# Mixture-of-experts tail on one core: index lists converted once, gathered rows in four buffers, the b2 sum placed behind the output

## The chip, the cores and the metric

One Trainium2 chip, one of its cores. The time is the device time of one execution of the whole program, in microseconds (us), as a median of several runs; beside it stands one execution that the hardware profiler recorded, whose trace is read below. Engines are named as the profile names them: PE is TensorE's matmuls and PEld its weight loads, DVE is VectorE, ACT ScalarE, POOL GpSimd, SP SyncE. POOL also issues the gathers and scatters (indirect DMAs).

## The reference

8 sequences of 512 tokens with 256 columns go through a sparse cross-attention, a self-attention, and then a feed-forward part with 8 experts, each token to one of them. The change touches the last part alone:

```python
hn2 = _layernorm(x, ln2_g, ln2_b).reshape(-1, h)
logits = hn2 @ gate_w + gate_b
idx = jnp.argmax(logits, axis=-1)
mid = jax.nn.relu(jnp.einsum('th,ehf->etf', hn2, w1) + b1[:, None, :])   # 8 experts, 256 -> 1024
y = jnp.einsum('etf,efh->eth', mid, w2) + b2[:, None, :]                 # 1024 -> 256
moe = y[idx, jnp.arange(hn2.shape[0])]
return x + moe.reshape(b, s, h)
```

The kernel computes each token for its own expert only.

## The kernel before

The program has two blocks that run one after the other. The first (lines up to about 1420) is the attention, with an order of work written out by hand; it leaves in DRAM one row of 512 numbers per token, `rows_d`: the normalized token and the residual. The second block (from line 1442) is the experts, and the change is in it alone.

The second block first sorts. DVE finds each token's expert from the logits, counts, and lays the 4096 tokens out in at most 39 tiles of 128 slots (`ETILES`), each tile for one expert. The tiles form two runs: even tiles walk through one half of the sorted list and odd tiles through the other, so that consecutive tiles of the same parity mostly have the same expert. The records go to `rec` (lines 1521 to 1528 and 1558): for each slot and tile the token, the row of the weights (`wix`), and the expert (`ex`). If a tile has the expert of the tile two before, its weight index lies out of bounds and the weight gather moves nothing, so the weights stay in place. PE finds the tokens by 32 matmuls (line 1640).

Then come the 39 tiles, unrolled, with everything in pairs (`q = n % 2`): rows, both weights, intermediate results, output. Each engine walks through its own list; semaphores tie them together. For tile n:

- PE (`tile`, line 1630): layer 1 of tile n+1 (line 1616, 32 matmul records), turn of tile n+2 (line 1606: two transposes of the gathered rows), layer 2 of tile n (line 1627, 16 records).
- ACT: first half of relu with bias b1 into `mid` (line 1661), then the copy of the turned rows of the next tile with scale and bias (line 1653).
- DVE (`tile`, line 1571): second half of `mid` (line 1577), `resb` = residual + b2 (line 1584; b2 is the last row of the second weights), `gix` (line 1588: the three indices of tile n+2 from float to integer), then `put_out` of tile n-1 (line 1563): `sid` (the scatter's index, float to integer) and `ot` = layer 2 + `resb`.
- POOL (`tile`, line 1705): gather of w1 of tile n+2 (about 1 MB where the expert changes), gather of its rows (256 KB), gather of w2 of tile n+1, scatter of the output of tile n-1.

POOL's rows gather of n+2 waits for `gix`, for the turn of tile n and for `resb` of tile n, since it overwrites the buffer of tile n. `gix` itself stands behind `resb` on DVE, and `resb` waits for the second weights of tile n.

Of the kernel before, what the change touches and what calls it, by code (L numbers as in the profile page):

```python
# [220 lines left out]
W1COLS = KT * FF + FT  # L221
W2COLS = FT * DM + DM
RUNS = SEGS // 2


DCON = {}
# [11 lines left out]
def program(nc, x, ctxT, maskb, wqT, wk, wv, wo, cols, fwq, fwk, fwv, fwo, bo, gate_w, gate_b,  # L238
            w1b, w2b, ident_in, dcon_in, out):
    ctx = ExitStack()  # L240
    with ctx:
        def sb(name, shape, dt=F32):
            return ctx.enter_context(nc.sbuf_tensor(name, shape, dt))
# [157 lines left out]
        def pair(name):  # L401
            return [sem(f"{name}{n}") for n in range(2)]

        gix_ready = pair("gix_ready")
        rows_in, w1_in, w2_in = pair("rows_in"), pair("w1_in"), pair("w2_in")
        turned, turned_out = pair("turned"), pair("turned_out")
        l1_full, l2_full = pair("l1_full"), pair("l2_full")
        mid_act, mid_dve = pair("mid_act"), pair("mid_dve")
# [1030 lines left out]
        at_row = sb("at_row", [P, TILES, P], F32R)  # L1439
        past = sb("past", [P, ETILES, E])  # L1440
        keep = sb("keep", [P, ETILES])
        rec = sb("rec", [P, ETILES, 3])


        gix = sb("gix", [P, 2, 3], U32)
        sid = sb("sid", [P, 2, 1], U32)
        rows = sb("rows", [P, 2, 2 * DM])
        znT2 = sb("znT2", [P, 2, KT, P])
        w1s = sb("w1s", [P, 2, W1COLS])
        w2s = sb("w2s", [P, 2, FT + 1, DM])  # L1450
# [4 lines left out]
        def dc(name):  # L1455
            a, n = DCON[name]
            return dcon[:, a:a + n]
# [18 lines left out]
        def _(dve):  # L1476
# [37 lines left out]
            while step < E:  # L1514
# [2 lines left out]
                c, step = 3 - c, 2 * step  # L1517


            ex, wix = rec[:, :, 2], rec[:, :, 1]  # L1520
            settle(v.tensor_tensor(past[:, :, :], dc("tile").unsqueeze(2).to_broadcast((P, ETILES, E)),
                                   cum[:, c, :].unsqueeze(1).to_broadcast((P, ETILES, E)), ALU.is_ge))
            settle(v.tensor_reduce(ex, past[:, :, :], AX.X, ALU.add))
            v.memset(keep[:, 0:2], 0.0)
            settle(v.tensor_scalar(ex, ex, float(E - 1), None, ALU.min))
            settle(v.tensor_tensor(keep[:, 2:], rec[:, 2:, 2], rec[:, 0:ETILES - 2, 2], ALU.is_equal))
            settle(v.scalar_tensor_tensor(wix, keep[:, :], float(E), ex, ALU.mult, ALU.add))
            settle(v.tensor_scalar(wix, wix, float(P), dc("part"), ALU.mult, ALU.add))
            for q in range(2):
                v.tensor_scalar(gix[:, q, 1:3], rec[:, q, 1:3], 0.0, None, ALU.add).then_inc(gix_ready[q], 1)  # L1530

            settle(v.tensor_tensor(base[:, :], cum[:, c, :], cum[:, 0, :], ALU.subtract))

# [21 lines left out]
            dve.wait_ge(tokens_full, 1)  # L1555
            for run in range(2):
                n = (ETILES + 1 - run) // 2
                ins = v.tensor_scalar(rec[:, run::2, 0], EO[1][:, run * RUNS:run * RUNS + n], float(TOK), None, ALU.add)
            settle(ins)
            for q in range(2):  # L1560
                v.tensor_scalar(gix[:, q, 0:1], rec[:, q, 0:1], 0.0, None, ALU.add).then_inc(gix_ready[q], 1)

            def put_out(j, q):
                dve.wait_ge(l2_full[q], reads(j, 1, 1))
                freed(dve, scattered[q], j, 16)
                v.tensor_scalar(sid[:, q, :], rec[:, bass.ds(2 * j + q, 1), 0], 0.0, None, ALU.add)\
                 .then_inc(ot_ready[q], 1)
                dve.wait_ge(resb_ready[q], reads(j, 1, 1))
                v.tensor_tensor(ot[:, q, :], EO[q][:, 0:DM], resb[:, q, :], ALU.add).then_inc(ot_ready[q], 1)

            def tile(j, q, n):

                dve.wait_ge(l1_full[q], reads(j, 2, 2))
                for f in range(FT // 2, FT):
                    o = EH[2 * q + 1]
                    c0 = (f - FT // 2) * P
                    ins = v.tensor_scalar(mid[:, q, f, :], o[:, c0:c0 + P], w1s[:, q, KT * FF + f:KT * FF + f + 1],  # L1577
                                          0.0, ALU.add, ALU.max)
                ins.then_inc(mid_dve[q], 1)

                dve.wait_ge(rows_in[q], reads(j, 16, 16))
                dve.wait_ge(w2_in[q], reads(j, 16, 16))
                freed(dve, ot_ready[q], j, 2)
                v.tensor_tensor(resb[:, q, :], rows[:, q, DM:2 * DM], w2s[:, q, FT, :], ALU.add)\  # L1584
                 .then_inc(resb_ready[q], 1)
                if n is None or n + 2 < ETILES:
                    dve.wait_ge(w1_in[q], reads(j, 16, 16))
                    v.tensor_scalar(gix[:, q, :], rec[:, bass.ds(2 * j + q + 2, 1), :].rearrange("p a c -> p (a c)"),  # L1588
                                    0.0, None, ALU.add).then_inc(gix_ready[q], 2)
                if n != 0:  # L1590
                    put_out(j - 1 + q, 1 - q)

            tiles(dve, tile)
            put_out((ETILES - 1) // 2, (ETILES - 1) % 2)
# [2 lines left out]
        def _(pe):  # L1597
# [2 lines left out]
            pe.matmul(ob[:, 0:TILES * E], dc("ones"), oh[:, :, :].rearrange("p t e -> p (t e)"))\  # L1600
              .then_inc(count_full, 1)

            def turn(j, q):
                pe.wait_ge(rows_in[q], reads(j, 16, 16))
                for k in range(KT):
                    ins = pe.transpose(ET[q][:, k * P:(k + 1) * P], rows[:, q, k * P:(k + 1) * P], ident[:, :])  # L1606
                ins.then_inc(turned[q], 1)

            def layer1(j, q):
# [11 lines left out]
            def layer2(j, q):  # L1621
                pe.wait_ge(w2_in[q], reads(j, 16, 16))
                pe.wait_ge(mid_act[q], reads(j, 1, 1))
                pe.wait_ge(mid_dve[q], reads(j, 1, 1))
                freed(pe, ot_ready[q], j, 2)
                for f in range(FT):
                    ins = pe.matmul(EO[q][:, 0:DM], mid[:, q, f, :], w2s[:, q, f, :], start=(f == 0), stop=(f == FT - 1))  # L1627
                ins.then_inc(l2_full[q], 1)

            def tile(j, q, n):  # L1630
                if n is None or n + 1 < ETILES:
                    layer1(j + q, 1 - q)
                if n is None or n + 2 < ETILES:
                    turn(j + 1, q)
                layer2(j, q)

            for t in range(TILES):
# [3 lines left out]
                                stop=(t == TILES - 1))  # L1641
            ins.then_inc(tokens_full, 1)
            for q in range(2):
                turn(0, q)
            layer1(0, 0)
            tiles(pe, tile)

# [1 line left out]
        def _(act):  # L1649
# [7 lines left out]
            def tile(j, q, n):  # L1657

                act.wait_ge(l1_full[q], reads(j, 2, 1))
                for f in range(FT // 2):  # L1660
                    ins = act.activation(mid[:, q, f, :], EH[2 * q][:, f * P:(f + 1) * P], ACT.Relu,
                                         bias=w1s[:, q, KT * FF + f:KT * FF + f + 1])
                ins.then_inc(mid_act[q], 1)
                if n is None or 0 < n and n + 1 < ETILES:
                    turned_to(j + q, 1 - q)

            for q in range(2):
# [4 lines left out]
        def _(pool):  # L1672
# [7 lines left out]
            def fetch_rows(j, q):  # L1680

                pool.wait_ge(gix_ready[q], reads(j, 2, 2))
                gather(rows[:, q, :], rows_d, gix[:, q, 0:1], rows_in[q], TOK)

            def fetch_w1(j, q):
                gather(w1s[:, q, :], w1b, gix[:, q, 1:2], w1_in[q], E * P - 1)

            def fetch_w2(j, q):
                gather(w2s[:, q, :, :].rearrange("p f d -> p (f d)"), w2b, gix[:, q, 1:2], w2_in[q], E * P - 1)

            def scatter(j, q):
                pool.wait_ge(ot_ready[q], reads(j, 2, 2))
                freed(pool, scattered[1 - q], j + q, 16)
                pool.sem_inc(p_gate, 1)
                gp.indirect_dma_start(out, bass.IndirectOffsetOnAxis(sid[:, q, 0:1], 0), ot[:, q, :], None,
                                      bounds_check=TOK - 1, oob_is_err=False).then_inc(scattered[q], 16)

            for q in range(2):
                pool.wait_ge(gix_ready[q], 1)
                fetch_w1(0, q)  # L1700
                fetch_w2(0, q)
            for q in range(2):
                fetch_rows(0, q)

            def tile(j, q, n):
                if n is None or n + 2 < ETILES:
                    pool.wait_ge(l1_full[q], reads(j, 2, 2))
                    pool.wait_ge(mid_act[q], reads(j, 1, 1))
                    pool.wait_ge(mid_dve[q], reads(j, 1, 1))
                    pool.wait_ge(gix_ready[q], reads(j + 1, 2, 2))  # L1710
                    fetch_w1(j + 1, q)
                    pool.wait_ge(turned[q], reads(j, 1, 1))
                    pool.wait_ge(resb_ready[q], reads(j, 1, 1))
                    fetch_rows(j + 1, q)
                if n is None or 0 < n < ETILES - 1:
                    pool.wait_ge(l2_full[1 - q], reads(j - 1 + q, 1, 1))
                    fetch_w2(j + q, 1 - q)
                if n != 0:
                    scatter(j - 1 + q, 1 - q)

            tiles(pool, tile)
            scatter((ETILES - 1) // 2, (ETILES - 1) % 2)
            for q in range(2):
                pool.wait_ge(scattered[q], 16 * ((ETILES + 1 - q) // 2))
    return nc
# [47 lines left out]
```

## Time and profile before

| | us |
|---|---|
| median of 3 runs | 1440.71 (1437.48 to 1445.87) |
| the profiled execution | 1438.7 |
| its span, first to last instruction | 1436.9 |
| mean granted TensorE clock in it, as a share of full speed | 0.954 |

| engine | busy us | share of the span |
|---|---|---|
| PE | 1306.4 | 91% |
| PEld | 937.3 | 65% |
| DVE | 941.9 | 66% |
| ACT | 853.5 | 59% |
| POOL | 641.7 | 45% |

The shares are means over the whole program; the experts are the last 377 us of it. In a timeline line the columns are start, duration of the merged group, engine, line, operation, out<-in, count, and in brackets the idle time of that engine before it with what ended it. Ends of matmuls are modelled, so a group of matmuls can seem to reach a little into the next one; from start to start is the safer reading. A wait whose releaser reads "issue" ended with nothing that the profile shows.

### The profile page before, as it was taken

The page shows a single profiled execution, that of the slowest core. Times are in us where ns is not written, and L with a number is a line of the kernel's source. Part 1 is how long each engine was busy: PE and PEld are TensorE (multiplying, and loading weights), DVE is VectorE, ACT ScalarE, POOL GpSimd, SP SyncE. Part 2 cuts the span into 40 slices and gives each one's busy share as a digit, 9 for nine tenths or more (in the row PEclk, how much of TensorE's full clock was granted, in tenths as well). Part 3 has the DMA queues.
Part 4 walks back from the last instruction along what each step waited for, and adds up shares of the span by engine and source line. Part 5 has one row for each costly group of instructions (what it writes and reads, how often), then busy time and mean ns, then how long its engine had stood idle before and what let it go on. Part 6 is the DMA issues. An engine that isn't in the chain of part 4 may idle for free. (4 is left out here: it accounts for less than half of the span.)

```text
span 1436.9 us, 26985 instructions
## 1 busy us (share of the span) xinstructions
PE 1306.4 (91%) x7138; PEld 937.3 (65%) x7138; DVE 941.9 (66%) x6186; ACT 853.5 (59%) x2061; POOL 641.7 (45%) x777
## 2 busy tenths in 40 slices
PE   7868799999999999999999999999845988899897
PEld 5545576666567576566666656655424988789886
DVE  4886988997996997998899799634344222222221
ACT  2334488697787878878879778778721222222221
POOL 2556453555456346356355545510023435455452
PEclk9888899999999999999999999999956999999998
DMA  5210651742553364174184255275114141411321
GB/s 184 80 60 11 160 91 29 177 98 61 136 128 77 87 154 87 68 161 92 37 191 93 58 130 122 62 172 103 43 53 147 46 164 52 157 56 56 106 71 54
DMA packets 103136, 140.55 MB, mean 98 GB/s; under 512 B 36482, under 2 KB 59656, under 8 KB 100936
## 3 DMA queue, kind: packets, MB, share of 16 engines
q1 hardware_dynamic: 86760, 106.51, 31.7%
q0 software_dynamic: 16224, 32.32, 6.9%
q8 instruction: 58, 0.95, 0.3%
q14 instruction: 94, 0.77, 0.2%
HBM read 161.81 MB, written 46.53 MB: 145 GB/s over the span
## 5 line engine op out<-in xcount | busy, mean ns | idle before, releaser
L1015 ACT ACTIVATE pt<-fr 128x512 f32<-128x512 f32 x512 | 277.2, 619 | 25.8 <-PE fr L615 22.7
L1246 DVE CUSTOM_DVE_ANT_0 over<-fr,over 128x256 f32<-128x256 f32 x512 | 198.1, 418 | 87.3 <-ACT over L1025 80.0
L1025 ACT ACTIVATE over<-fr 128x256 f32<-128x256 f32 x512 | 179.2, 391 | 54.2 <-PE fr L615 49.7
L615 PE MATMUL fr<-qs,ks 128*128 128x512 f32 x512 | 189.2, 452 | 3.7 <-DMA qs<-cT 1.3
L615 PE MATMUL fr<-ks,qs 128*128 128x256 f32 x512 | 171.7, 353 | 8.2 <-DVE nmax L1246 4.2
L1360 POOL TENSOR_TENSOR m<-m,e 128x1024 f32<-128x1024 f32 x32 | 75.8, 2369 | 189.8 <-DVE m L1182 189.8
L615 PEld LDWEIGHTS fr<-qs,ks 128*128 128x128 f32 x512 | 87.2, 189 | 86.4 <-issue 50.5
L615 PE MATMUL fr<-kd,qs 128*128 128x256 f32 x512 | 138.6, 285 | 0.0
L816 PE MATMUL ob<-pt,v 128*32 128x512 f32 x1024 | 136.4, 605 | 0.6 <-ACT pt L1015 0.5
L615 PEld LDWEIGHTS fr<-ks,qs 128*128 128x128 f32 x512 | 98.8, 193 | 43.7 <-DVE nmax L1246 24.9
L615 PE MATMUL xs<-M,xnT 128*128 128x512 f32 x256 | 122.7, 602 | 0.2 <-ACT xnT L874 0.2
L615 PE MATMUL xs<-VW,pT 128*128 128x256 f32 x512 | 120.9, 391 | 1.8 <-issue 1.7
L615 PEld LDWEIGHTS xs<-VW,pT 128*128 128x128 f32 x512 | 99.5, 197 | 16.4 <-issue 2.4
L615 PEld LDWEIGHTS fr<-kd,qs 128*128 128x128 f32 x512 | 99.7, 195 | 8.0 <-issue 4.8
L1677 POOL DMA_INDIRECT w1s<-w1b,gix x39 | 40.5, 1040 | 138.6 <-DVE gix L1588 116.4
L1653 ACT ACTIVATE znT<-fr,col 128x128 f32<-128x128 f32 x78 | 31.4, 453 | 106.6 <-PE fr L1606 106.6
L1159 DVE MAX8 lo<-lo 128x8 f32<-128x32 f32 x512 | 90.9, 178 | 0.0
L1153 DVE MAX8 lo<-lo 128x8 f32<-128x32 f32 x512 | 90.9, 178 | 0.0
L1154 DVE MAX8 nh<-nhi 128x8 f32<-128x32 f32 x512 | 90.4, 177 | 0.0
L1160 DVE MAX8 nh<-nhi 128x8 f32<-128x32 f32 x512 | 90.2, 176 | 0.0
L1157 DVE MATCH_REPLACE8 nhi<-nh,nhi 128x32 f32<-128x32 f32 x512 | 89.7, 175 | 0.0
L1156 DVE MATCH_REPLACE8 lo<-lo 128x32 f32<-128x32 f32 x512 | 89.6, 175 | 0.0
(210 smaller groups left out, 2945.4 us busy)
## 6 DMA issues: line engine op xcount, KB each, us to landing
parts_d<-parts SPq DMA_DIRECT2D x32, 512.0 KB, 4.1
ks<-parts_d SPq DMA_DIRECT2D x128, 128.0 KB, 3.9
qs<-parts_d SPq DMA_DIRECT2D x128, 128.0 KB, 4.2
xy_d<-xy SPq DMA_DIRECT2D x32, 256.0 KB, 3.6
kd<-diff_d SPq DMA_DIRECT2D x128, 64.0 KB, 4.2
xyf<-xy_d SPq DMA_DIRECT2D x32, 256.0 KB, 3.7
rows_d<-row SPq DMA_DIRECT2D x32, 256.0 KB, 3.4
diff_d<-diff SPq DMA_DIRECT2D x16, 256.0 KB, 2.3
```

The source lines that it names most:

```text
L615: return pe.matmul(o, l, r, start=first, stop=last)
L816: ins = pe.matmul(ob[VC * h:VC * h + VC, :], v32[:, t, 4 * g + h, :], pt[:, t % 2, h, :], start=(t == 0), stop=(t == NT - 1))
L1015: act.activation(pt[:, t % 2, h, :], fr_bank(b, "st", 16 * g + n)[:, :], ACT.Exp, scale=D ** -0.5)\
L1025: act.activation(over[:, (16 * g + n + 64 * b) % NREL, :], fr_bank(b, "fs", 16 * g + n)[:, S // 2:S], ACT.Relu)\
L1153: v.max(lo17[:, h, 1:9], lv[:, h, :])
L1154: ins = v.max(nh17[:, h, 0:8], nv[:, h, :])
L1156: v.match_replace(lv[:, h, :], lo17[:, h, 1:9], lv[:, h, :], -BIG)
L1157: ins = v.match_replace(nv[:, h, :], nh17[:, h, 0:8], nv[:, h, :], -BIG)
L1159: v.max(lo17[:, h, 9:17], lv[:, h, :])
L1160: ins = v.max(nh17[:, h, 8:16], nv[:, h, :])
L1246: v.tensor_tensor_reduce(rest, fr_bank(b, "fs", 16 * g + n)[:, 0:S // 2], rest, 1.0, -BIG, ALU.add, ALU.max, nmax[:, g % 2, 4 * h + t:4 * ...
L1360: gp.tensor_tensor(m[:, :, :], m[:, :, :], e[:, :, :], ALU.mult).then_inc(em_ready, 1)
```

## The change

`rec`, `gix` and `sid` go. Two lists of unsigned integers for all tiles take their place, `weight_list` and `token_list`, each written once; POOL's gathers and the scatter read a column of them. The rows have four buffers (`NROWS`), with one semaphore each; three are fetched ahead of the first tile, and in tile n the rows of n+3 are fetched, behind waits for the turn and `resb` of tile n-1. On DVE `put_out` of tile n-1 stands ahead of `resb` of tile n. `fetch_w2` gets a wait for `resb` of n-1. The order of PE and of ACT stays.

```diff
+NROWS = 4
...
-        rec = sb("rec", [P, ETILES, 3])
-        gix = sb("gix", [P, 2, 3], U32)
-        sid = sb("sid", [P, 2, 1], U32)
-        rows = sb("rows", [P, 2, 2 * DM])
+        ex = sb("ex", [P, ETILES])
+        wix = sb("wix", [P, ETILES])
+        weight_list = sb("weight_list", [P, ETILES], U32)
+        token_list = sb("token_list", [P, ETILES], U32)
+        rows = sb("rows", [P, NROWS, 2 * DM])
...
-            settle(v.tensor_scalar(wix, wix, float(P), dc("part"), ALU.mult, ALU.add))
-            for q in range(2):
-                v.tensor_scalar(gix[:, q, 1:3], rec[:, q, 1:3], 0.0, None, ALU.add).then_inc(gix_ready[q], 1)
+            v.tensor_scalar(weight_list[:, :], wix[:, :], float(P), dc("part"), ALU.mult, ALU.add)\
+             .then_inc(weights_listed, 1)
...
-                ins = v.tensor_scalar(rec[:, run::2, 0], EO[1][:, run * RUNS:run * RUNS + n], float(TOK), None, ALU.add)
-            settle(ins)
-            for q in range(2):
-                v.tensor_scalar(gix[:, q, 0:1], rec[:, q, 0:1], 0.0, None, ALU.add).then_inc(gix_ready[q], 1)
+                v.tensor_scalar(token_list[:, run::2], EO[1][:, run * RUNS:run * RUNS + n], float(TOK), None, ALU.add)\
+                 .then_inc(tokens_listed, 1)
             def put_out(j, q):
                 dve.wait_ge(l2_full[q], reads(j, 1, 1))
                 freed(dve, scattered[q], j, 16)
-                v.tensor_scalar(sid[:, q, :], rec[:, bass.ds(2 * j + q, 1), 0], 0.0, None, ALU.add)\
-                 .then_inc(ot_ready[q], 1)
                 dve.wait_ge(resb_ready[q], reads(j, 1, 1))
                 v.tensor_tensor(ot[:, q, :], EO[q][:, 0:DM], resb[:, q, :], ALU.add).then_inc(ot_ready[q], 1)
...
                 ins.then_inc(mid_dve[q], 1)
-
-                dve.wait_ge(rows_in[q], reads(j, 16, 16))
-                dve.wait_ge(w2_in[q], reads(j, 16, 16))
-                freed(dve, ot_ready[q], j, 2)
-                v.tensor_tensor(resb[:, q, :], rows[:, q, DM:2 * DM], w2s[:, q, FT, :], ALU.add)\
-                 .then_inc(resb_ready[q], 1)
-                if n is None or n + 2 < ETILES:
-                    dve.wait_ge(w1_in[q], reads(j, 16, 16))
-                    v.tensor_scalar(gix[:, q, :], rec[:, bass.ds(2 * j + q + 2, 1), :].rearrange("p a c -> p (a c)"),
-                                    0.0, None, ALU.add).then_inc(gix_ready[q], 2)
                 if n != 0:
                     put_out(j - 1 + q, 1 - q)
+                dve.wait_ge(rows_in[n % NROWS], 16 * (n // NROWS + 1))
+                dve.wait_ge(w2_in[q], reads(j, 16, 16))
+                freed(dve, ot_ready[q], j, 1)
+                v.tensor_tensor(resb[:, q, :], rows[:, n % NROWS, DM:2 * DM], w2s[:, q, FT, :], ALU.add)\
+                 .then_inc(resb_ready[q], 1)
...
-            def turn(j, q):
-                pe.wait_ge(rows_in[q], reads(j, 16, 16))
+            def turn(n):
+                q, slot_n = n % 2, n % NROWS
+                pe.wait_ge(rows_in[slot_n], 16 * (n // NROWS + 1))
...
-            for q in range(2):
-                pool.wait_ge(gix_ready[q], 1)
-                fetch_w1(0, q)
-                fetch_w2(0, q)
-            for q in range(2):
-                fetch_rows(0, q)
+            pool.wait_ge(weights_listed, 1)
+            for n in range(2):
+                fetch_w1(n)
+                fetch_w2(n)
+            pool.wait_ge(tokens_listed, 2)
+            for n in range(NROWS - 1):
+                fetch_rows(n)
             def tile(j, q, n):
-                if n is None or n + 2 < ETILES:
+                if n + 2 < ETILES:
                     pool.wait_ge(l1_full[q], reads(j, 2, 2))
                     pool.wait_ge(mid_act[q], reads(j, 1, 1))
                     pool.wait_ge(mid_dve[q], reads(j, 1, 1))
-                    pool.wait_ge(gix_ready[q], reads(j + 1, 2, 2))
-                    fetch_w1(j + 1, q)
-                    pool.wait_ge(turned[q], reads(j, 1, 1))
-                    pool.wait_ge(resb_ready[q], reads(j, 1, 1))
-                    fetch_rows(j + 1, q)
-                if n is None or 0 < n < ETILES - 1:
-                    pool.wait_ge(l2_full[1 - q], reads(j - 1 + q, 1, 1))
-                    fetch_w2(j + q, 1 - q)
-                if n != 0:
-                    scatter(j - 1 + q, 1 - q)
+                    fetch_w1(n + 2)
+                if n + NROWS - 1 < ETILES:
+                    if n > 0:
+                        pool.wait_ge(turned[1 - q], (n - 1) // 2 + 1)
+                        pool.wait_ge(resb_ready[1 - q], (n - 1) // 2 + 1)
+                    fetch_rows(n + NROWS - 1)
+                if 0 < n < ETILES - 1:
+                    pool.wait_ge(l2_full[1 - q], (n - 1) // 2 + 1)
+                    pool.wait_ge(resb_ready[1 - q], (n - 1) // 2 + 1)
+                    fetch_w2(n + 1)
+                if n > 0:
+                    scatter(n - 1)
```

## Rows read from the trace of the kernel before

**Rows 1.** Windows by stage (start:end, length, busy by engine, PEclk, DMA, GB/s).

```profile
1097.79:1117.71 19.92, 15.49 (x86) 13.99 (x87) 3.07 (x12) 4.70 (x14) 3.98 (x4) 0.78 0.13 37
1117.71:1417.96 300.25, 274.58 (x1801) 253.08 (x1800) 73.68 (x287) 70.07 (x216) 143.87 (x142) 0.97 0.28 90
```

**Rows 2.** Waits in tiles 2 to 38 (total us, times, longest).

```profile
POOL w1s L1677 <- DVE gix L1588: 104.3, 34, 6.8
...
PE fr L1606 <- DMA rows<-rows_d,gix: 25.4, 16, 3.7
```

**Rows 3.** Timeline of PE: one tile without wait, one with, the last layer 1.

```profile
1117.71 3.73 PE L1616 MATMUL xs<-znT,w1s 128*128 128x128 f32 x32
1121.28 0.38 PE L1606 MATMUL fr<-ident,rows 128*128 128x128 f32 x2
1121.50 3.62 PE L1627 MATMUL ob<-w2s,mid 128*128 128x256 f32 x16
1124.96 3.73 PE L1616 MATMUL fr<-znT,w1s 128*128 128x128 f32 x32
...
1190.40 0.44 PE L1606 MATMUL fr<-ident,rows 128*128 128x128 f32 x2 [3.65 <-DMA rows<-rows_d,gix]
1190.68 5.35 PE L1627 MATMUL ob<-w2s,mid 128*128 128x256 f32 x16
...
1417.96 3.73 PE L1616 MATMUL xs<-znT,w1s 128*128 128x128 f32 x32
```

**Rows 4.** A window of 2 us behind a wait of PE.

```profile
1172.00:1174.00 2.00, 2.00 (x6) 1.64 (x5) 0.50 (x2) 0.00 (x0) 0.00 (x0) 0.50 0.01 5
```

**Rows 5.** Timeline of DVE and POOL in one tile.

```profile
1214.47 1.13 DVE L1577 TENSOR_SCALAR mid<-fr,w1s 128x128 f32<-128x128 f32 x4 [3.09 <-PE fr L1616]
...
1215.84 0.16 DVE L1588 TENSOR_SCALAR gix<-rec 128x3 uint32<-128x3 f32 x1
1217.01 1.03 POOL L1677 DMA_INDIRECT w1s<-w1b,gix  x1 [2.61 <-DVE gix L1588]
1218.35 0.99 POOL L1677 DMA_INDIRECT rows<-rows_d,gix  x1 [0.31 <-issue]
...
1219.65 1.00 POOL L1677 DMA_INDIRECT w2s<-w2b,gix  x1 [0.30 <-DVE ot L1569]
```

**Rows 6.** Issue to landing in the tiles, in this order: w1, w2, rows.

```profile
DMA to landing us min/median/max: 2.1/2.1/6.0
...
DMA to landing us min/median/max: 2.1/2.3/7.6
...
DMA to landing us min/median/max: 3.2/3.4/6.7
```

**Rows 7.** Timeline of DVE in the start: the two pairs of conversions.

```profile
1075.18 0.24 DVE L1530 TENSOR_SCALAR gix<-rec 128x2 uint32<-128x2 f32 x2
...
1093.42 0.21 DVE L1561 TENSOR_SCALAR gix<-rec 128x1 uint32<-128x1 f32 x2
```

**Rows 8.** Timeline of POOL: w1 and w2 in a tile where both load.

```profile
1162.20 1.04 POOL L1677 DMA_INDIRECT w1s<-w1b,gix  x1 [3.26 <-DVE gix L1588]
...
1165.28 0.99 POOL L1677 DMA_INDIRECT w2s<-w2b,gix  x1 [0.74 <-DVE ot L1569]
```

**Rows 9.** Timeline of PE in the start: layer 1 of tile 1, turn of tile 2.

```profile
1104.90 3.74 PE L1616 MATMUL fr<-znT,w1s 128*128 128x128 f32 x32
1112.29 0.44 PE L1606 MATMUL fr<-ident,rows 128*128 128x128 f32 x2 [3.66 <-DMA rows<-rows_d,gix]
```

**Rows 10.** Timeline of POOL and DVE: issues beside DVE's work.

```profile
1078.07 2.33 POOL L1677 DMA_INDIRECT w2s<-w2b,gix  x1 [0.31 <-issue]
...
1255.97 1.00 POOL L1677 DMA_INDIRECT rows<-rows_d,gix  x1 [0.31 <-issue]
1256.21 1.13 DVE L1577 TENSOR_SCALAR mid<-xs,w1s 128x128 f32<-128x128 f32 x4 [2.20 <-PE xs L1616]
```

More of the change, by code:

```diff
@@ L402, in pair @@
             return [sem(f"{name}{n}") for n in range(2)]
-        gix_ready = pair("gix_ready")
-        rows_in, w1_in, w2_in = pair("rows_in"), pair("w1_in"), pair("w2_in")
+        weights_listed, tokens_listed = sem("weights_listed"), sem("tokens_listed")
+        rows_in, w1_in, w2_in = [sem(f"rows_in{n}") for n in range(NROWS)], pair("w1_in"), pair("w2_in")
         turned, turned_out = pair("turned"), pair("turned_out")
@@ L1517, in _ @@
                 c, step = 3 - c, 2 * step
-            ex, wix = rec[:, :, 2], rec[:, :, 1]
             settle(v.tensor_tensor(past[:, :, :], dc("tile").unsqueeze(2).to_broadcast((P, ETILES, E)),
                                    cum[:, c, :].unsqueeze(1).to_broadcast((P, ETILES, E)), ALU.is_ge))
-            settle(v.tensor_reduce(ex, past[:, :, :], AX.X, ALU.add))
+            settle(v.tensor_reduce(ex[:, :], past[:, :, :], AX.X, ALU.add))
             v.memset(keep[:, 0:2], 0.0)
-            settle(v.tensor_scalar(ex, ex, float(E - 1), None, ALU.min))
-            settle(v.tensor_tensor(keep[:, 2:], rec[:, 2:, 2], rec[:, 0:ETILES - 2, 2], ALU.is_equal))
-            settle(v.scalar_tensor_tensor(wix, keep[:, :], float(E), ex, ALU.mult, ALU.add))
-            settle(v.tensor_scalar(wix, wix, float(P), dc("part"), ALU.mult, ALU.add))
-            for q in range(2):
-                v.tensor_scalar(gix[:, q, 1:3], rec[:, q, 1:3], 0.0, None, ALU.add).then_inc(gix_ready[q], 1)
+            settle(v.tensor_scalar(ex[:, :], ex[:, :], float(E - 1), None, ALU.min))
+            settle(v.tensor_tensor(keep[:, 2:], ex[:, 2:], ex[:, 0:ETILES - 2], ALU.is_equal))
+            settle(v.scalar_tensor_tensor(wix[:, :], keep[:, :], float(E), ex[:, :], ALU.mult, ALU.add))
+            v.tensor_scalar(weight_list[:, :], wix[:, :], float(P), dc("part"), ALU.mult, ALU.add)\
+             .then_inc(weights_listed, 1)
             settle(v.tensor_tensor(base[:, :], cum[:, c, :], cum[:, 0, :], ALU.subtract))
@@ L1601, in _ @@
               .then_inc(count_full, 1)
-            def turn(j, q):
-                pe.wait_ge(rows_in[q], reads(j, 16, 16))
+            def turn(n):
+                q, slot_n = n % 2, n % NROWS
+                pe.wait_ge(rows_in[slot_n], 16 * (n // NROWS + 1))
                 for k in range(KT):
-                    ins = pe.transpose(ET[q][:, k * P:(k + 1) * P], rows[:, q, k * P:(k + 1) * P], ident[:, :])
+                    ins = pe.transpose(ET[q][:, k * P:(k + 1) * P], rows[:, slot_n, k * P:(k + 1) * P], ident[:, :])
                 ins.then_inc(turned[q], 1)
@@ L1624, in layer2 @@
                 pe.wait_ge(mid_dve[q], reads(j, 1, 1))
-                freed(pe, ot_ready[q], j, 2)
+                freed(pe, ot_ready[q], j, 1)
                 for f in range(FT):
@@ L1630, in tile @@
             def tile(j, q, n):
-                if n is None or n + 1 < ETILES:
+                if n + 1 < ETILES:
                     layer1(j + q, 1 - q)
-                if n is None or n + 2 < ETILES:
-                    turn(j + 1, q)
+                if n + 2 < ETILES:
+                    turn(n + 2)
                 layer2(j, q)
@@ L1643, in _ @@
             for q in range(2):
-                turn(0, q)
+                turn(q)
             layer1(0, 0)
@@ L1663, in tile @@
                 ins.then_inc(mid_act[q], 1)
-                if n is None or 0 < n and n + 1 < ETILES:
+                if 0 < n < ETILES - 1:
                     turned_to(j + q, 1 - q)
@@ L1678, in gather, with fetch_rows, fetch_w1, fetch_w2 @@
                                       oob_is_err=False).then_inc(signal, 16)
[L1680 to L1692, printed above, removed]
+            def fetch_rows(n):
+                gather(rows[:, n % NROWS, :], rows_d, token_list[:, n:n + 1], rows_in[n % NROWS], TOK)
+            def fetch_w1(n):
+                gather(w1s[:, n % 2, :], w1b, weight_list[:, n:n + 1], w1_in[n % 2], E * P - 1)
+            def fetch_w2(n):
+                gather(w2s[:, n % 2, :, :].rearrange("p f d -> p (f d)"), w2b, weight_list[:, n:n + 1], w2_in[n % 2],
+                       E * P - 1)
+            def scatter(n):
+                j, q = n // 2, n % 2
+                pool.wait_ge(ot_ready[q], j + 1)
                 freed(pool, scattered[1 - q], j + q, 16)
                 pool.sem_inc(p_gate, 1)
-                gp.indirect_dma_start(out, bass.IndirectOffsetOnAxis(sid[:, q, 0:1], 0), ot[:, q, :], None,
+                gp.indirect_dma_start(out, bass.IndirectOffsetOnAxis(token_list[:, n:n + 1], 0), ot[:, q, :], None,
                                       bounds_check=TOK - 1, oob_is_err=False).then_inc(scattered[q], 16)
-            for q in range(2):
-                pool.wait_ge(gix_ready[q], 1)
-                fetch_w1(0, q)
-                fetch_w2(0, q)
-            for q in range(2):
-                fetch_rows(0, q)
+            pool.wait_ge(weights_listed, 1)
[5 more added lines that the diff above has]
+                fetch_rows(n)
             def tile(j, q, n):
-                if n is None or n + 2 < ETILES:
+                if n + 2 < ETILES:
                     pool.wait_ge(l1_full[q], reads(j, 2, 2))
@@ L1709, in tile @@
                     pool.wait_ge(mid_dve[q], reads(j, 1, 1))
-                    pool.wait_ge(gix_ready[q], reads(j + 1, 2, 2))
-                    fetch_w1(j + 1, q)
-                    pool.wait_ge(turned[q], reads(j, 1, 1))
-                    pool.wait_ge(resb_ready[q], reads(j, 1, 1))
-                    fetch_rows(j + 1, q)
-                if n is None or 0 < n < ETILES - 1:
-                    pool.wait_ge(l2_full[1 - q], reads(j - 1 + q, 1, 1))
-                    fetch_w2(j + q, 1 - q)
-                if n != 0:
-                    scatter(j - 1 + q, 1 - q)
+                    fetch_w1(n + 2)
[4 more added lines that the diff above has]
+                    fetch_rows(n + NROWS - 1)
+                if 0 < n < ETILES - 1:
+                    pool.wait_ge(l2_full[1 - q], (n - 1) // 2 + 1)
[3 more added lines that the diff above has]
+                    scatter(n - 1)
             tiles(pool, tile)
-            scatter((ETILES - 1) // 2, (ETILES - 1) % 2)
+            scatter(ETILES - 1)
             for q in range(2):
```

## The prediction

> **What bounds the kernel now.** I read the stages first, then the waits inside the one that the change touches, then the order of instructions in a tile, then the landings. The attention part, up to about 1060 us, is not edited. The experts split into a start (turn of tile 0 to layer 1 of tile 2) and 36 like tiles [rows 1]. The 36 tiles take 300.25 us, 8.34 each; PE is busy 274.58 of them, POOL 143.87 with 142 issues, so 1.01 per issue. No engine but PE is near its limit. PE's only listed wait there is on the gathered rows: 25.4 us in 16 waits; POOL waits 104.3 us for the index copy `gix`, which DVE makes anew for each tile [rows 2].
>
> The order of PE shows the price of that wait [rows 3]. A tile without it runs layer 1 at 1117.71, turn at 1121.28, layer 2 at 1121.50 and the next layer 1 at 1124.96: 3.57 + 0.22 + 3.46 = 7.25 us. A tile with it stands 3.65 us ahead of the turn at 1190.40, and then its layer 2 takes 5.35 us rather than 3.62. The granted clock explains the second part: 0.50 from 1172 to 1174, behind such a wait, so the 1.2 GHz level in place of 2.4 [rows 4]. So a long wait costs its length and about 1.7 us more.
>
> Why the rows come late is in the instructions of a tile [rows 5]. DVE's last `mid` ends at 1215.60; then `resb`, which needs the second weights, then `gix` (ends 1216.00); POOL starts w1's fetch 1.01 later, and the rows' only 0.31 after that is issued, at 1218.35. They take 3.2 to 6.7 us to land [rows 6]. Layer 1 of 3.57 us doesn't cover that; and where a second weight lands late, `resb`, `gix` and the rows all move back with it.
>
> **The change, part by part.**
> 1. Lists converted once. It removes 37 `gix` copies and, in the output, 39 `sid` copies. They cost PE nothing themselves, as DVE is a quarter busy; what goes is the chain w2 landed, `resb`, `gix`, POOL. In the start two pairs of conversions go from the path to the first rows: 0.24 and 0.21 us [rows 7]. The list's own conversion takes the place of an arithmetic write of the same size, so it adds nothing. Gain 0.4.
>
> 2. Rows three ahead in four buffers. I count from X, the end of layer 1 of tile n, in a schedule where PE never waits. DVE's `mid` end at X+1.3, POOL issues w1 of tile n+2 at X+2.3 (the latency of 1.0 above), rows of n+3 at X+3.6, w2 of n+1 at X+4.9, the scatter at X+6.2. Rows of n+3 land by X+10.3 at the slowest landing of 6.7. Their turn is due two layers 1, two layers 2 and one turn more later, plus the third layer 1 left out: 0.22+3.46+3.57+0.22+3.46+3.57 = X+14.5. That leaves 4.2 us at worst, 7.5 at the median of 3.4. The two waits that POOL makes ahead of the rows name tile n-1's turn and `resb`, both done a tile before. So the rows' wait should be gone at every tile.
>
> What is late next? The weights. w1 of n+2 lands at X+2.3+6.0 = X+8.3; its layer 1 is due at X+10.9, so 2.6 us are left. w2 of n+1 lands at X+4.9+7.6 = X+12.5; its layer 2 is due at X+10.9+3.57+0.22 = X+14.7, so 2.2 are left. The 7.6 is the fetch at 1165.28, which had w1's real load of 1162.20 ahead of it in the same queue [rows 8], so both loads together are already in it. No wait is left for PE in that account, and I take zero for it; the other end is in the rivals.
>
> 3. The sum with b2 behind the output. DVE now does `ot` of n-1 (at layer 2's end, X+3.7) and then `resb` of n, by X+4.9. Queued behind the second weights on DVE are then only the `mid` of n+1, whose layer 1 ends at X+7.25. If w2 is later than that, these `mid` wait, and with them w1 of n+3; but layer 2 of n waits for the same w2 anyway, so PE loses nothing beyond that. `fetch_w2` gets a wait on `resb` of n-1, done a tile earlier: nothing. The output no longer stands behind a late w2, which frees POOL's scatter; that is off PE's path.
>
> 4. One gather more in the start. It is third in POOL's queue, behind the two that PE waits for, so it delays only w1 of tile 2, which is asked for some 9 us later: nothing. It brings the rows of tile 2 before their turn.
>
> **The sum.** Start: layer 1 of tile 1 begins at 1104.90 [rows 9]. With no wait, layer 1 of tile 2 begins 3.57 + 0.22 + 3.46 later, at 1112.15, where it began at 1117.71: 5.6 saved, of which 3.66 is the wait at 1112.29 [rows 9]. Tiles 2 to 38: 36 x 7.25 = 261.0 in place of 300.25: 39.2 saved. That agrees with its parts: 25.4 of waits, five layers 2 at the low clock by 1.7 (8.5), and 5.3 in short waits that the modelled matmul ends cover. Conversions: 0.4. Together 45.2. The profiled execution has 1438.7 us (span 1436.9), so 1393.5; the median of the three runs lies 2.0 above that execution, so I name 1395.
>
> **One rule weighed.** POOL's issue of the rows at 1255.97 lies across the start of DVE's four `mid` of 1256.21 and takes 1.00 us, as any other does [rows 10]. The Trainium skill, page "SBUF — State Buffer", section "SBUF: two separate sides", says that GpSimd can't write DMA descriptors while VectorE holds the port pair that the two share, and gives about 620 ns alone against 3100 overlapped. By that rule a step that places DVE's work over POOL's issues could lose more than the whole gain. The row doesn't show it, so the sum stands without it; the mechanism is rival B.
>
> **Rivals.**
> A, the weights become the wait. Eight experts over two runs of tiles, with the first pair loaded in the start, leave six or seven changes of expert. For it: the margins of 2.2 and 2.6 us are thin against landings of 6 to 7.6, and PE, POOL and the loads now come closer together. Against: the slowest landing in the trace had both loads in flight. It decides once w2 lands over 9.8 us after issue. If each of six changes then costs 2 us and a low-clock layer of 1.7, that is 22: 1417; half of them 1406. Chance 0.16.
>
> B, slower: POOL's issue becomes the bound. Each tile needs four issues in order, now 4 x (1.01 + 0.31) = 5.3 of 7.25 us. It decides for a loss from 8.34 / 4 - 0.31 = 1.78 us per issue. One issue of 2.33 stands in the trace, w2 at 1078.07, while DVE passed over large tiles and a load filled the queue [rows 10]. At 2.33 for all, a tile is 10.6 us and the kernel 1438.7 + 36 x 2.2 - 6 = 1512. Against: the tiles' mean of 1.01. Chance 0.03.
>
> C, no change worth naming: the wait that the trace puts on the rows is also ended by something that the edit leaves (a weight at the same moment), so only the start's 6 us are saved: 1433 to 1435. Against: turns read only the rows and the identity, so nothing else is waited for there. Chance 0.03.
>
> **How the numbers follow.** Forecast 0.78: PE back to back, 1395, own range 1387 (a run half a per cent lower) to 1403 (a tile of 7.45 in place of 7.25 adds 7). With half of rival A the range goes to 1408; what lies above holds about 0.14. A measurement here tells about 0.5% from no change. Faster by over that: forecast and A, 0.94; within it: C, 0.03; slower: B, 0.03.
>
> **What would show it.** Right: PE has no wait on the rows after the first turns; layers 1 start 7.25 us apart throughout; no layer 2 over 4 us after tile 1; POOL starts w1 1.0 us after the last `mid`. Wrong: a PE wait that moved to layer 1 or layer 2 beside a w1s or w2s landing (A); POOL issues over 1.3 us in the tiles (B); turns that still wait (C). The forecast falls if a tile that loads no weight takes over 7.5 us.

## The result, and the profile after

| | before | after |
|---|---|---|
| median, us | 1440.36 (1437.48 to 1445.87, 4 runs) | 1390.47 (1388.63 to 1390.89, 4 runs) |
| ratio after / before | | 0.9647, 95% interval 0.9617 to 0.9677 |
| span of the profiled execution | 1436.9 | 1389.1 |
| busy share PE / DVE / ACT / POOL | 91 / 66 / 59 / 45% | 92 / 67 / 62 / 46% |

The change saves 49.9 us by the medians and 47.8 by the two profiled executions; 1395 was forecast. The windows by stage of the changed kernel answer to [rows 1] (columns as there):

```profile
1094.72:1108.70 13.98, 13.15 (x87) 12.34 (x87) 2.59 (x9) 4.71 (x14) 3.24 (x5) 0.84 0.18 52
1108.70:1369.52 260.82, 260.82 (x1802) 245.95 (x1800) 68.14 (x216) 70.23 (x216) 144.03 (x142) 1.00 0.32 103
```

The 36 tiles take 260.82 us in place of 300.25, and PE is busy in all of them, at the full clock. POOL's 142 issues take 144.03 us, as before. The list of waits, answering to [rows 2], has these lines on w1's gather, PE's turns and `resb`, over the whole block of the experts (total, times, longest):

```profile
POOL w1s L1670 <- DVE mid L1573: 76.9, 32, 8.8
...
PE fr L1599 <- DMA rows<-rows_d,token_list: 5.4, 2, 4.6
...
DVE resb L1582 <- DMA w2s<-w2b,weight_list: 3.4, 3, 1.6
```

Both waits of PE are the first two turns, ahead of which nothing can run. The wait of w1's gather now mostly ends with the relu (`mid`), not with an index. The timeline around tiles 7 to 9 shows the order that [rows 3, 5] had, at the place where both weights load at once:

```profile
1144.92 3.73 PE L1609 MATMUL fr<-znT,w1s 128*128 128x128 f32 x32
1148.49 0.38 PE L1599 MATMUL fr<-ident,rows 128*128 128x128 f32 x2
1148.70 1.12 DVE L1573 TENSOR_SCALAR mid<-fr,w1s 128x128 f32<-128x128 f32 x4 [2.82 <-PE fr L1609]
1150.80 1.04 POOL L1670 DMA_INDIRECT w1s<-w1b,weight_list  x1 [2.27 <-DVE mid L1573]
1152.14 0.99 POOL L1670 DMA_INDIRECT rows<-rows_d,token_list  x1 [0.31 <-issue]
...
1152.37 0.42 DVE L1565 TENSOR_TENSOR ot<-xs,resb 128x256 f32<-128x256 f32 x1 [2.55 <-PE xs L1620]
1152.71 0.41 DVE L1582 TENSOR_TENSOR resb<-rows,w2s 128x256 f32<-128x256 f32 x1
1153.44 1.00 POOL L1670 DMA_INDIRECT w2s<-w2b,weight_list  x1 [0.31 <-issue]
1154.74 1.03 POOL L1688 DMA_INDIRECT out<-ot,token_list  x1 [0.30 <-issue]
...
1161.50 0.43 DVE L1582 TENSOR_TENSOR resb<-rows,w2s 128x256 f32<-128x256 f32 x1 [1.46 <-DMA w2s<-w2b,weight_list]
...
1163.20 3.62 PE L1620 MATMUL xs<-w2s,mid 128*128 128x256 f32 x16
```

Counted from the end of layer 1 of tile 7 (X = 1148.49), w1 of tile 9 goes out at X+2.3, the rows of tile 10 at X+3.65, w2 of tile 8 at X+4.95, the scatter at X+6.25. The second weights have landed at X+13.0, where `resb` starts, and layer 2 begins at X+14.7, so this race is won by 1.7 us. It isn't the closest one. Near the end of the block POOL starts a gather of w1 at 1298.12, 3.4 us after the last `mid` (which ended at 1294.72) and not 1.0 after it, and the profile shows nothing that it waited for. Below are that gather and PE's layer 1 that reads its weights (this list ends at 1305):

```profile
1298.12 1.04 POOL L1670 DMA_INDIRECT w1s<-w1b,weight_list  x1 [4.69 <-issue]
...
1304.31 0.94 PE L1609 MATMUL fr<-znT,w1s 128*128 128x128 f32 x7
```

The weights land 5.6 us after the issue, at 1303.72, and so 0.6 us ahead of their layer 1. The same idle stretch of POOL, 4.7 us ahead of the same gather, stands in p3_old_order, p7_index_first and v1_wait_later of the table below; its cause stays open. A little later the second weights fetched at 1306.04 land after 7.7 us, and their layer 2 starts 1.6 us behind that.

### The profile page after: what moved, and what is told of

Its sections match the earlier page's. It is cut to its first block and busy times, and to the rows that moved or that the text cites. A ratio compares the mean times of both kernels' runs of the same rounds, so it can differ in the third digit from the quotient of the medians.

```text
span 1389.1 us, 26833 instructions
## 1 busy us (share of the span) xinstructions
PE 1284.7 (92%) x7138; PEld 924.2 (67%) x7138; DVE 935.5 (67%) x6106; ACT 854.5 (62%) x2061; POOL 641.8 (46%) x777
## 5 line engine op out<-in xcount | busy, mean ns | idle before, releaser
L1353 POOL TENSOR_TENSOR e<-s,mx 128x1024 f32<-128x1024 f32 x32 | 60.9, 1903 | 63.4 <-issue 36.9
L1670 POOL DMA_INDIRECT w1s<-w1b,weight_list x39 | 40.5, 1039 | 106.6 <-DVE mid L1573 76.9
```

## Where the time went, in all runs

The span of each kernel's profiled execution is cut at four places of the timeline: the issue of the constants' load `dcon`, with which the experts' block begins, and the start of PE's layer 1 of tiles 0, 2 and 38. "Block" is all from `dcon` on; the median is over all executions. Times in us; the ratio is against the kernel before on the same chip.

| kernel | median | ratio, interval | block | to tile 0 | to tile 2 | 36 tiles | rest |
|---|---|---|---|---|---|---|---|
| before | 1440.4 | | 376.3 | 39.1 | 18.0 | 300.3 | 18.9 |
| after | 1390.5 | 0.962 to 0.968 | 331.2 | 38.9 | 12.0 | 260.8 | 19.6 |
| p1_lists | 1420.0 | 0.982 to 0.994 | 358.2 | 38.7 | 16.0 | 284.7 | 18.9 |
| p2_lists_order | 1477.5 | 1.025 to 1.033 | 417.9 | 38.6 | 19.7 | 340.8 | 18.9 |
| p3_old_order | 1393.8 | 0.966 to 0.973 | 331.9 | 38.7 | 12.9 | 260.8 | 19.6 |
| p4_buffers | 1415.4 | 0.980 to 0.988 | 352.4 | 38.9 | 12.9 | 281.0 | 19.6 |
| p7_index_first | 1396.3 | 0.966 to 0.975 | 331.9 | 38.9 | 12.7 | 260.8 | 19.5 |
| p5_three | 1409.3 | 0.975 to 0.982 | 350.9 | 38.4 | 19.8 | 273.4 | 19.2 |
| p6_three_first | 1393.0 | 0.967 to 0.972 | 331.8 | 38.9 | 13.1 | 260.8 | 19.0 |
| m1_all_weights | 1396.7 | 0.969 to 0.973 | 335.3 | 38.3 | 13.7 | 263.7 | 19.6 |
| m2_one_issue | 1394.7 | 0.969 to 0.974 | 335.3 | 38.7 | 12.9 | 260.8 | 22.9 |
| m3_two_issues | 1415.4 | 0.979 to 0.988 | 353.3 | 38.8 | 13.3 | 281.5 | 19.7 |
| m4_half_layer2 | 1335.5 | 0.925 to 0.931 | 273.0 | 38.5 | 11.2 | 205.9 | 17.3 |
| v1_wait_later | 1395.7 | 0.967 to 0.975 | 331.5 | 37.8 | 13.3 | 260.8 | 19.6 |

Ahead of the block stands the attention, the same in all of them; it ends between 1057.7 and 1063.5 in these 14 executions. A difference of totals under some 5 us therefore says little about the experts, and the column of the 36 tiles is the one to read: six kernels agree there to 0.01 us. "To tile 2" also moves with the clock in the first layer 1, as the last section shows.

## The experiments

**The lists alone.** Two row buffers, and `resb` ahead of the output as before:

```diff
-NROWS = 4
+NROWS = 2
...
+                if n + 2 < ETILES:
+                    pool.wait_ge(turned[q], n // 2 + 1)
+                    pool.wait_ge(resb_ready[q], n // 2 + 1)
+                    fetch_rows(n + 2)
```

> The lists alone: two row buffers, rows of n+2 fetched in tile n behind its turn and resb, resb ahead of the output as before. Theory (the rows come late because their gather is issued behind resb and w1): w1 goes out 0.4 us earlier, so quiet tiles no longer wait, but the six w1 loads and the six late w2 still push the rows back by 1 to 3 us each, and the start keeps its 3.7 us and a low-clock layer. 1424 us, 1415 to 1430. Rival (the per-tile index copies were the cost): 1395 or less.

1420.0 us. The tiles take 284.7, 15.5 less than before, and PE still waits for rows, 16.5 us in 14 waits (list of waits in tiles 2 to 38, columns as above):

```profile
PE fr L1599 <- DMA rows<-rows_d,token_list: 16.5, 14, 2.5
```

So the chain through the index copies was part of the cost, but the waits behind the weight loads stay, as the theory had it.

**Lists and the new order on DVE.** As above, with the output ahead of `resb` as in the change:

```diff
+                if n != 0:
+                    put_out(j - 1 + q, 1 - q)
...
-                if n != 0:
-                    put_out(j - 1 + q, 1 - q)
```

> Lists and the new DVE order, but two row buffers. Theory: resb now ends 4.8 us after layer 1, rows go out at 5.8 and land at 9.1, where the turn is due at 7.25, so every tile waits some 1.9 us: 37 x 1.9 and the start give 1467 us, 1455 to 1475, slower than before. Rival (the order is harmless by itself): like the lists alone, 1424.

1477.5 us, slower than before, 2.5 over the range, and 56 us in the tiles over the lists alone. The timeline of one tile:

```profile
1303.94 0.44 PE L1599 MATMUL fr<-ident,rows 128*128 128x128 f32 x2 [1.48 <-DMA rows<-rows_d,token_list]
...
1308.23 0.41 DVE L1582 TENSOR_TENSOR resb<-rows,w2s 128x256 f32<-128x256 f32 x1
1309.80 0.99 POOL L1670 DMA_INDIRECT rows<-rows_d,token_list  x1 [4.15 <-issue]
...
1313.14 0.44 PE L1599 MATMUL fr<-ident,rows 128*128 128x128 f32 x2 [1.72 <-DMA rows<-rows_d,token_list]
```

From turn to turn it is 9.20 us: `resb` stands behind the output of the tile before and so waits for its layer 2, the rows' gather waits for `resb`, the turn for the rows. The expectation of 9.1 was near for a quiet tile; the mean is 340.8 / 36 = 9.47, and 36 times the difference, 13 us, covers the 10.5 that the total has above the expected 1467. The third part of the change is harmless only because the second one is there.

**The old order with everything else of the change.** The same two lines of `put_out`, moved back behind `resb` in the changed kernel:

```diff
-                if n != 0:
-                    put_out(j - 1 + q, 1 - q)
...
+                if n != 0:
+                    put_out(j - 1 + q, 1 - q)
```

> The whole change with resb put back ahead of the output. Theory (with rows three ahead nobody on the path waits for either): as the changed kernel, 1390.5 us within 1.5. Rival (a late w2 that holds up the output counts): 3 to 8 us more, with a wait of PE's layer 2 on ot.

1393.8 us by the total, 1.8 over the margin that was given; but the attention ended at 1062.0 in its profile against 1057.9. The tiles take 260.82, to the last digit what the changed kernel takes, and PE has no wait in them. The order itself is worth nothing here.

**Four buffers, the weight index still per tile.** The token list stays, and DVE's order is the old one; the weights' index of n+2 is converted behind `resb` of n, as before:

```diff
-            v.tensor_scalar(weight_list[:, :], wix[:, :], float(P), dc("part"), ALU.mult, ALU.add)\
-             .then_inc(weights_listed, 1)
...
+                if n + 2 < ETILES:
+                    dve.wait_ge(w1_in[q], reads(j, 16, 16))
+                    v.tensor_scalar(gix[:, q, :], wix[:, n + 2:n + 3], 0.0, None, ALU.add).then_inc(gix_ready[q], 1)
```

> Four row buffers three ahead with the token list, but the weight index of each tile still converted on DVE behind resb, and resb ahead of the output. Theory: quiet tiles run at 7.25 us; where w2 of tile n is late, the index copy, w1, rows and w2 of n+1 move back, and a second load right behind (tiles 8/9 and 16/17) then lands some 2 us late: 1397 us, 1394 to 1400. Rival (the weight list is worth nothing): 1390.5.

1415.4 us: the theory was wrong by 18, the rival more so. The rows are early, and PE waits for weights instead (waits in tiles 2 to 38):

```profile
DVE resb L1581 <- issue: 131.1, 29, 9.3
...
PE ob L1624 <- DMA w2s<-w2b,gix: 6.2, 3, 3.3
PE xs L1613 <- DMA w1s<-w1b,gix: 5.0, 3, 2.6
```

With two smaller entries PE's listed waits on weights come to 12.3 us; the rest of the 20.2 that the tiles take over the changed kernel lies in slow layers behind them (up to 5.41 us) and in pieces that the list doesn't name. `resb` waits in 29 tiles, not only where a load is late. Its timeline shows a ring:

```profile
1202.65 0.43 DVE L1581 TENSOR_TENSOR resb<-rows,w2s 128x256 f32<-128x256 f32 x1 [5.96 <-issue]
...
1202.99 0.15 DVE L1585 TENSOR_SCALAR gix<-wix 128x1 uint32<-128x1 f32 x1
...
1204.14 1.03 POOL L1674 DMA_INDIRECT w1s<-w1b,gix  x1 [3.17 <-DVE gix L1585]
1205.48 0.99 POOL L1674 DMA_INDIRECT rows<-rows_d,token_list  x1 [0.31 <-issue]
...
1206.78 1.00 POOL L1674 DMA_INDIRECT w2s<-w2b,gix  x1 [0.31 <-issue]
...
1209.10 0.42 DVE L1581 TENSOR_TENSOR resb<-rows,w2s 128x256 f32<-128x256 f32 x1 [4.60 <-issue]
...
1245.97 5.41 PE L1624 MATMUL ob<-w2s,mid 128*128 128x256 f32 x16 [3.30 <-DMA w2s<-w2b,gix]
```

`resb` of one tile needs its second weights; the index stands behind `resb`; w1 waits for the index; w2 of the next tile stands behind w1 in POOL's order; and the next `resb` needs that w2. (The list names no releaser for `resb`; it starts 2.3 us after w2's issue at 1206.78, as long as w2 takes to land at the median in [rows 6].) One turn of the ring takes 6.45 us (1202.65 to 1209.10) even where nothing is moved, of 7.25. So a late load is made good by only 0.8 us a tile, and the next load comes on top: here PE stands 3.3 us, and its layer 2 then runs at 5.41 us.

**The index out of the ring.** As the run before, with four index slots, so that the conversion of n+2 can stand ahead of `resb`; as many conversions, another place:

```diff
-        gix = sb("gix", [P, 2, 1], U32)
+        gix = sb("gix", [P, 4, 1], U32)
...
                 ins.then_inc(mid_dve[q], 1)
+                if n + 2 < ETILES:
+                    if n > 1:
+                        dve.wait_ge(w2_in[q], reads(j, 16, 0))
+                    v.tensor_scalar(gix[:, (n + 2) % 4, :], wix[:, n + 2:n + 3], 0.0, None, ALU.add)\
+                     .then_inc(gix_ready[q], 1)
```

> As the run with four buffers and the weight index converted per tile, but with four index slots, so that the conversion stands ahead of resb on DVE and no longer waits for the second weights. Theory (what cost 20 us there is the loop w2 landed, resb, index, w1, rows, w2 of the next tile, which takes 6.5 of 7.25 us and so recovers from a late load by only 0.75 us a tile; not the conversion itself): the experts' block from the load of dcon to the end takes 331 to 333 us, the kernel 1388 to 1396. Rival (per-tile conversions are dear wherever they stand): 345 us for the block, 1405 or more.

The block takes 331.9 us and the tiles 260.81; the total of 1396.3 lies 0.3 above the range, with the attention ending at 1062.7. The ring was the cost of 20 us, not the conversions. What the weight list of the change does is to cut that ring.

**Three buffers.** One line, `NROWS = 3`: the rows of n+2 are fetched in tile n, behind w1.

> The whole change with three row buffers: rows of n+2 fetched in tile n, still behind w1 of n+2 in POOL's order. Theory: in quiet tiles they land 7.0 us after layer 1 and are due at 7.25; behind each of six w1 loads they land 1.4 to 3 us late: 1404 us, 1400 to 1409. Rival (two ahead is enough): 1390.5.

1409.3 us, 0.3 above the range. The tiles take 273.4, 12.6 more than the changed kernel, with the 13 that the expectation had for them. What it left out is the start: with `NROWS - 1` gathers there, only two rows are fetched, and the third turn waits as before the change, 3.27 us and a slow layer; "to tile 2" is 19.8 in place of 12.0.

**Three buffers, rows ahead of w1.** The two blocks of POOL's `tile` change places:

```diff
+                if n + NROWS - 1 < ETILES:
...
+                    fetch_rows(n + NROWS - 1)
                 if n + 2 < ETILES:
...
                     fetch_w1(n + 2)
-                if n + NROWS - 1 < ETILES:
...
-                    fetch_rows(n + NROWS - 1)
```

> Three row buffers, the rows' gather ahead of w1's in POOL's order. Theory (what makes the third tile ahead needful is the weight load in front of the rows, not the latency): rows land 3 us or more before their turn, w1 still before its layer 1: 1390.5 us within 1.5. Rival (w1 pushed back 1.3 us is late at the loads): 3 to 8 us more.

1393.0 us, 1.0 over the margin, and the tiles 260.82. A third tile ahead is needed only because w1's fetch stands in front of the rows. The edit takes the rows out from behind w1's waits, its issue and its load at once; which of the three counts most isn't separated.

**Every tile loads both weights.** The mark "same expert as two tiles before" is set to nothing, so all weight gathers load, 1 MB and more each:

```diff
-            settle(v.scalar_tensor_tensor(wix[:, :], keep[:, :], float(E), ex[:, :], ALU.mult, ALU.add))
+            settle(v.scalar_tensor_tensor(wix[:, :], keep[:, :], 0.0, ex[:, :], ALU.mult, ALU.add))
```

> The changed kernel, but every tile loads both weights although most have them already: some 2.6 MB a tile, 361 GB/s at 7.25 us. Theory (the margins of 2 to 3 us were worked out with both loads in flight): 1390 to 1396 us, tiles at 7.25. Rival A (the loads become the wait): 1407 us and up, with PE waiting on w1s or w2s in most tiles.

1396.7 us, 0.7 above the range; the tiles take 263.7, 2.9 more. A window over most of them, and PE's waits:

```profile
1112.31:1370.00 257.69, 256.15 (x1761) 240.09 (x1762) 68.14 (x210) 68.32 (x210) 141.69 (x141) 1.00 0.97 355
```

```profile
PE fr L1609 <- DMA w1s<-w1b,weight_list: 1.1, 1, 1.1
PE xs L1609 <- DMA w1s<-w1b,weight_list: 1.1, 2, 0.7
```

The landings of its second weights:

```profile
DMA to landing us min/median/max: 7.1/8.9/10.7
```

The DMA engines are 97% busy at 355 GB/s, w2 takes 8.9 us to land at the median, and PE waits 2.2 us in all. Rival A of the prediction, weights as the wait, is worth 2.9 us here, with six times the loads.

**One and two empty gathers more on POOL.** In each tile, all indices out of bounds (the second kernel has two of them):

```diff
                 if n > 0:
                     scatter(n - 1)
+                for k in range(1):
+                    if n > 0:
+                        pool.wait_ge(spare_in[k], 16 * n)
+                    gather(spare[:, k, :], rows_d, nowhere[:, 0:1], spare_in[k], TOK)
```

> One gather more on POOL per tile, all its indices out of bounds, so nothing is moved: five issues of 1.31 us, 6.6 of the tile's 7.25. Theory (POOL is off the path up to 7.25): 1390.5 us within 1.5. Rival B (POOL is near the bound): 20 us or more above.

> Two empty gathers more on POOL per tile: six issues of 1.31 us, 7.9 in a tile of 7.25. Theory: now POOL sets the pace; the weights' slack of 2 to 6 us is used up first, then a tile takes 7.9: 1405 us, 1398 to 1415, with PE waiting on w1s or w2s in the later tiles. Rival (an empty gather is nearly free): 1390.5.

With one, the tiles take the same 260.82, but the total is 2.7 over the margin. The 4 us more in its block stand ahead of tile 2 (0.9, the slower clock in the first layer 1, which takes 5.64 us from start to start in place of 4.73) and behind tile 38 (3.3). There the last scatter is issued 12.0 us after layer 1 of tile 38, as in the changed kernel, and lands 2.4 us later; what adds the 3.3 behind that isn't shown. With two, the tiles take 281.5, and the total is 0.4 above the range. POOL's timeline of the latter, from one w1 to the next:

```profile
1192.34 1.00 POOL L1674 DMA_INDIRECT w1s<-w1b,weight_list  x1 [0.30 <-issue]
1193.64 0.99 POOL L1674 DMA_INDIRECT rows<-rows_d,token_list  x1 [0.30 <-issue]
1194.94 1.00 POOL L1674 DMA_INDIRECT w2s<-w2b,weight_list  x1 [0.30 <-issue]
1196.24 1.03 POOL L1692 DMA_INDIRECT out<-ot,token_list  x1 [0.30 <-issue]
1197.57 1.04 POOL L1674 DMA_INDIRECT spare<-rows_d,nowhere  x1 [0.30 <-DVE ot L1569]
1198.91 0.99 POOL L1674 DMA_INDIRECT spare<-rows_d,nowhere  x1 [0.31 <-issue]
1200.21 1.00 POOL L1674 DMA_INDIRECT w1s<-w1b,weight_list  x1 [0.30 <-issue]
```

POOL never rests and needs 7.87 us a tile. PE still starts most tiles 7.25 us apart, as POOL's lag first uses up the slack of the weights; it pays where weights load, with 11.0 us of listed waits on them and layers 1 of up to 6.63 us behind those. So the bound of rival B is real, and lies between five and six issues; the change has four.

**Half of layer 2.** Four of the eight steps of layer 2 are left out, so half of the inner columns don't enter the output:

```diff
-                for f in range(FT):
+                for f in range(FT // 2):
```

> Half of layer 2 is left out (4 of its 8 column blocks), 1.73 us of PE less per tile. If PE alone sets the tiles: 39 x 1.73 less, 1323 us. Theory: PE sets quiet tiles at 5.52 us, but the weights' margins shrink below zero at the six changes (w1 0.6 us late, w2 1.8 late, and some layers at the low clock): 1338 us, 1330 to 1346. Rival (something other than PE sets the tiles now): 1370 or more.

1335.5 us. The tiles take 205.9, 5.72 each, where PE alone would need 5.52; PE waits 4.8 us for w1 and 0.8 for w2, where the theory had w2 as the later one. So PE sets the tiles of the changed kernel: of the 36 x 1.73 = 62.3 us that it no longer works there, 54.9 come off the time, and the weights hold most of the rest.

**The constants' wait later.** DVE's wait for `dcon` is put behind the first two steps of the sort:

```diff
-            dve.wait_ge(dcon_loaded, 16)
...
+            dve.wait_ge(dcon_loaded, 16)
             settle(v.tensor_tensor(ow[:, :, :], oh[:, :, :], dc("order").unsqueeze(1).to_broadcast((P, TILES, E)),
```

> The changed kernel, with DVE's wait for the constants dcon moved behind the first two steps of the sort, which don't read them. Theory: the two steps of 0.46 us each now run in the 3 us for which DVE waited: the block takes 330.3 us in place of 331.2, the tiles 260.8 as in the changed kernel; by time alone, 0.9 us is too little to be told. Rival (the constants' load was asked for by SP at the end of the block before and sets the start): the same 330.3, so none by the total; the sort's place in the timeline tells.

The block takes 331.5, 1.2 more than the theory's 330.3. The stretch to tile 0 shrinks from 38.9 to 37.8 us, and the stretch to tile 2 gives as much back (13.3 against 12.0), with a clock that rose later, as the last section shows. Other kernels with the same sort have 38.3 to 38.9 in that stretch, so 0.5 of the 1.1 us lies outside that spread. No gain by the total can be claimed: 1395.7 us.

## Why the prediction was right, and where it was not

- **The tiles.** 39.2 us forecast, 300.25 - 260.82 = 39.4 measured. Tiles start 260.82 / 36 = 7.245 us apart, and the clock stays at its upper level.
- **The start.** 5.6 forecast, from layer 1 of tile 1 to that of tile 2; there it is 12.81 before and 7.25 after, so 5.6. The table's "to tile 2" shows 6.0, because the first layer 1 took 4.73 us from start to start and not 5.17, with a clock that rose earlier; that part is chance. The conversions: 0.4 forecast, 39.1 - 38.9 = 0.2 to 0.3 between these two executions, 0.2 to 0.8 with the other kernels that convert both lists once, so the term can't be told finer. Behind tile 38, 0.6 were lost that no step had: from the issue of the last scatter to the end it is 7.6 us in place of 6.9, and no run shows why.
- **The sum.** 45.2 forecast, 376.3 - 331.2 = 45.0 measured in the block. That the two meet to 0.2 is partly luck, as the clock's 0.4 and the 0.6 at the end nearly cancel; four other kernels whose tiles also take 260.8 with no gather added have blocks of 331.5 to 331.9, so 44.4 to 44.8. The rest of the 47.8 between the two spans is the attention, 2.8 us shorter in that execution; since it differs by up to 5.8 between runs of the same code, it isn't put down to the change. For the profiled execution the forecast was 1393.5, and 1390.9 came, lower by those 2.8 less the 0.2. The 1395 that was named had a median 2.0 above the profiled execution in it, and now the median lies 0.4 below.
- **The split among the parts was wrong.** Step 1 gave the lists 0.4 us beyond the chain that they cut, and step 2 gave the rows' fetch the rest. By the runs, the lists alone take 15.5 us from the tiles, the four buffers with the token list 19.3, and with the weight list too it is 39.4. The step that failed named the chain from w2 to the index, but not that POOL's order closes it to a ring with w2 of the next tile; with that ring, four buffers leave 20 us in the tiles, 12.3 of them listed waits of PE on weights.
- **What is late next.** Zero was right for the weights, but with less to spare than reckoned. Beside tiles 7 to 9, w2 won by 1.7 us, not 2.2: it landed by X+13.0, 0.5 later. w1 was given 2.6 us, and at 1304.31 it had 0.6, as POOL's start 1.0 us after the last `mid` was 3.4 there. No step had that delay, and that it cost nothing was luck.
- **Rival A** was priced too high: its condition was over 9.8 us from w2's issue to landing, and with loads in every tile, up to 10.7 us, it cost 2.9 us in all, not 11 to 22. **Rival B** names a real bound: POOL sets the tile as soon as its issues need over 7.25 us, as six of 1.31 did; but the change's four need 5.25. On the rule weighed there: the gather of 1152.14 lies across `ot` and `resb` on DVE and takes 0.99 us, so the lock of the Trainium skill's page "SBUF — State Buffer", section "SBUF: two separate sides", shows no effect on these forms here either. **Rival C** fell with the waits of PE.
- **The sum with b2 behind the output**: nothing, as forecast, and harmful without the buffers.

## What to carry to other kernels

Follow a wait through every queue that it passes until it comes back to its own start: a ring that takes nearly a whole period hides in quiet tiles and turns one late load into many. Work out for each transfer when it lands and when it is due in a schedule without waits; here that gave the time of the block to under 1 us. Then ask how much delay of an issue the margins bear: one that the profile doesn't explain left 0.6 us of 2.6. If a small transfer waits behind a large one in the same queue, putting it first can do the work of one more buffer.

## What the hardware showed beyond that

- A gather whose indices are all out of bounds holds POOL as long as one that moves 1 MB does in the tiles: 0.99 to 1.18 us, 1.03 at the median, in m3_two_issues, against 1.04 to 1.05 for w1 in m1_all_weights, where every tile loads it, and 0.30 to the next. In the start of the changed kernel, of four such loads issued in a row, the second held POOL for 2.33 us and the fourth for 2.06; no run separates why.
- The first layer 1 of the block begins at a granted clock of 0.50, the 1.2 GHz level, and how soon the clock rises differs between executions of the same work: the granted clock in windows of 2 us was 0.50, 0.71 and 1.00 from 1096 on in the changed kernel, while with the later wait it stayed at 0.50 up to 1104 and rose over 0.62. One window of either, both some 2 us into that layer (columns as in [rows 1]):

```profile
1098.00:1100.00 2.00, 2.00 (x14) 2.00 (x14) 0.00 (x0) 0.13 (x1) 0.00 (x0) 0.71 0.00 0
```

```profile
1102.00:1104.00 2.00, 2.00 (x12) 2.00 (x11) 0.00 (x0) 0.00 (x1) 0.00 (x0) 0.50 0.00 0
```

From layer 1 of tile 0 to that of tile 1 it is 4.73 us in the one and 6.05 in the other. That alone moves "to tile 2" by 1.3 us, as much as a small edit.
- DMA at 355 GB/s and 97% busy through 258 us cost PE 2.9 us in 36 tiles, 2.2 of them listed waits.
